# Layer 2's node features begun in layer 1's last batch but one, five of them through the bank of the last batch's weights

**Profiler page.** The page is one execution under the profiler, slowest core; times in us unless marked ns, Lnnn a source line. Parts: engine busy times, 40 slices in busy tenths (PEclk is TensorE's granted clock), DMA queues, the critical chain, the costliest instruction groups (busy, mean ns, idle before and its releaser), DMA issues. The chain is left out here.

```text
span 3060.9 us, 59315 instructions
## 1 busy us (share of the span) xinstructions
PE 2188.7 (72%) x10990; PEld 1793.5 (59%) x10990; DVE 2168.1 (71%) x8175; ACT 1033.2 (34%) x2722; POOL 1874.1 (61%) x1982
## 2 busy tenths in 40 slices
PE   7999991566666666666683566666766666679999
PEld 4666661455556555556572455565665555556668
DVE  6777764677778777777764677777777777777742
ACT  3555550233333333333330233333333333344420
POOL 1222226777777777777657777777777777514433
PEclk9999995777777777777795777777777777789989
DMA  4111114444444444444325444444444444312204
GB/s 145 45 45 45 45 39 139 112 112 113 112 111 112 112 113 112 112 112 112 91 89 151 113 112 112 112 112 111 113 112 112 112 113 112 85 56 66 62 29 141
DMA packets 167522, 303.35 MB, mean 99 GB/s; under 512 B 44371, under 2 KB 110165, under 8 KB 166790
## 3 DMA queue, kind: packets, MB, share of 16 engines
q0 software_dynamic: 84864, 228.80, 28.2%
q1 hardware_dynamic: 80278, 71.66, 7.6%
q10 hardware_dynamic: 2160, 0.86, 0.1%
HBM read 268.07 MB, written 33.08 MB: 98 GB/s over the span
## 5 line engine op out<-in xcount | busy, mean ns | idle before, releaser
L858 POOL DMA_INDIRECT rows<-table,idx_now x1664 | 1580.6, 950 | 506.9 <-issue 480.7
L1297 PE MATMUL p_part<-window,scaled 128*128 128x128 f32 x6656 | 1237.6, 351 | 221.6 <-DVE scaled L1055 139.5
L1297 PEld LDWEIGHTS p_part<-window,scaled 128*128 128x128 f32 x6656 | 1109.1, 254 | 311.8 <-ACT acc L1192 161.2
L1192 ACT ACTIVATE acc<-p_part 128x254 f32 x1664 | 637.2, 383 | 1232.7 <-PE p_part L1297 1140.7
L1055 DVE TENSOR_TENSOR scaled<-rows,p_w 128x512 f32<-128x512 f32 x832 | 565.4, 680 | 58.4 <-ACT fades L1178 58.4
L1065 DVE SCALAR_TENSOR_TENSOR acc<-acc,fades,p_part 128x1 f32 x3328 | 556.0, 208 | 32.9 <-ACT acc L1192 25.1
L1051 DVE TENSOR_TENSOR window<-p_w,rel 128x256 f32<-128x256 f32 x832 | 349.1, 420 | 125.2 <-PE p_part L1297 71.5
L459 POOL DMA_INDIRECT er_start<-fe,start_i x49 | 48.9, 999 | 308.0 <-DVE fe L544 308.0
L1248 PE MATMUL p_e<-ident,el 128*128 128x128 f32 x52 | 20.5, 394 | 283.8 <-ACT el L1168 283.8
L942 DVE TENSOR_TENSOR e<-p_e,er_now 128x128 f32<-128x128 f32 x52 | 15.2, 292 | 252.5 <-PE p_e L1248 252.5
L633 PE MATMUL p_z<-w1a,xnT 128*128 128x512 f32 x392 | 186.6, 598 | 0.5 <-ACT xnT L579 0.5
(11 more groups left out here) (298 smaller groups left out, 2509.4 us busy)
## 6 DMA issues: line engine op xcount, KB each, us to landing
rows<-table,idx_now POOLq DMA_INDIRECT x1664
table<-fe SPq DMA_DIRECT2D x49, 132.0 KB, 1.8
table<-fe_next SPq DMA_DIRECT2D x49, 132.0 KB, 1.9
x_rows<-xm SPq DMA_DIRECT2D x49, 128.0 KB, 1.7
x<-x_rows SPq DMA_DIRECT2D x49, 128.0 KB, 2.2
x<-in_x SPq DMA_DIRECT2D x48, 128.0 KB, 2.1
jx<-in_x SPq DMA_DIRECT2D x48, 128.0 KB, 2.2
out<-y SPq DMA_DIRECT2D x48, 128.0 KB, 1.7
```

What stands on the lines that cost most here:

```text
L858: nc.gpsimd.indirect_dma_start(out=rows[q][:, s, :], out_offset=None, in_=d[f"table{layer}"], in_offset=bass.IndirectOffsetOnAxis(ap=idx_n ...
L1192: A(c.acc[:, :, bass.ds(at[s % 8] + 1, P - 1)], p_part[s % RING][:, 0:2 * P].rearrange("p (a n) -> p a n", a=2)[:, :, 1:P], ACT.Copy).then ...
L1297: m = M(p_part[s % RING][:, a * P:(a + 1) * P], scaled[:, at, s % 2, a * P:(a + 1) * P], window[:, at, s % 2, :], start=True, stop=True)
```

**Timings so far.**

| what | before |
|---|---|
| median of three runs | 3064.25 us |
| profiled execution, its own time | 3063.06 us |
| profiled execution, span of the profile | 3060.9 us |
| busy: TensorE, VectorE, GpSimd, ScalarE | 72%, 71%, 61%, 34% |
| mean granted TensorE clock, share of full speed | 0.809 |
| first and last copy of node features (L883) start | 1546.1 and 1604.9 us |
| scatters of node features (L868), mean of the 49 | 981 ns |

**Task.**

```python
def _gat_layer(h, W, attn_l, attn_r, bias, src, dst):
    feat = (h @ W.T).reshape(-1, H, HID)
    el = einsum('nhd,hd->nh', feat, attn_l)
    er = einsum('nhd,hd->nh', feat, attn_r)
    e = leaky_relu(el[src] + er[dst], NEG_SLOPE)
    a = softmax of e over the edges of one dst
    out = segment_sum(a[:, :, None] * feat[src], dst, num_segments=N)
    return relu(out + bias).reshape(-1, H * HID)
...
h = _gat_layer(h, W1, al1, ar1, b1, src, dst)     # layer 1
h = _gat_layer(h, W2, al2, ar2, b2, src, dst)     # layer 2: feat, el, er of all nodes come first
```

**Modification.** The schedules `RECTIFIED_AT` and `FEATURES_AT` now count 64 steps, over the last two batches (steps 0 to 31 are the last batch but one). A node tile is given the first free step at which its edges are done: one in a step of the batch before, two or one (even or odd steps) in the last batch, none in steps 27 to 29. That gives node tiles 0 to 4 to steps 22 to 26, tiles 5 and 6 to steps 30 and 31, tiles 7 to 42 to the last batch and 43 to 48 to the end. A chunk m of four tiles is rectified in step 4m + 21, and its tiles are taken from step 4m + 22. Tiles 0 to 4 go through `p_w[1]`, the bank in which the last batch's weights will be turned; the turning waits until the fifth has been copied out. The copy of `iota` in that bank moves from column 256 to 384.

```diff
@@ -58,6 +58,11 @@
 def known_below(j, n):
 
     return isinstance(j, int) and j < n
+
+
+def known(j, n):
+
+    return isinstance(j, int) and j == n
 
 
 def a_tile(j):
@@ -681,14 +686,21 @@
     return -(-(E - N + P * (j + 1)) // P)
 
 
+LAST_TWO = ET - 2 * TPB
+TURNED_AT = 27
+FREE_AT = 30
+
 RECTIFIED_AT = {}
 for _m in range(len(NODE_CHUNKS)):
-    _s = max(0, complete_after(4 * _m + 3) + 3 - (ET - TPB))
-    RECTIFIED_AT.setdefault(min(_s, TPB), []).append(_m)
-FEATURES_AT = {t: [] for t in range(TPB + 1)}
+    RECTIFIED_AT.setdefault(min(max(0, complete_after(4 * _m + 3) + 3 - LAST_TWO), 2 * TPB), []).append(_m)
+FEATURES_AT = {t: [] for t in range(2 * TPB + 1)}
+_t = 0
 for _j in range(NT):
-    _s = max(max(0, complete_after(4 * (_j // 4) + 3) + 4 - (ET - TPB)), 1 + 5 * _j // 7)
-    FEATURES_AT[min(_s, TPB)].append(_j)
+    _t = max(_t, complete_after(4 * (_j // 4) + 3) + 4 - LAST_TWO)
+    while _t < 2 * TPB and (TURNED_AT <= _t < FREE_AT or len(FEATURES_AT[_t]) == (1 if _t < TPB or _t % 2 else 2)):
+        _t += 1
+    FEATURES_AT[min(_t, 2 * TPB)].append(_j)
+EARLY = sum(len(FEATURES_AT[t]) for t in range(TURNED_AT))
 
 
 def edges(c, layer):
@@ -749,7 +761,7 @@
         run_sum, full_sum, prob, node_sum = turned_e, e, run_max, node_max
         p_fade = p_carry[:, 320:320 + 2 * TPB]
         wt = [p[:, 0:BP] for p in p_w]
-        iota = [p[:, 256:256 + P] for p in p_w]
+        iota = [p[:, 384:384 + P] for p in p_w]
 
         (idx_ready, prep_by_dve, prep_by_pe, prep_by_act, scaled_ready, mm_done, copied, fixed, cleared) = sems(
             nc, ctx, *(f"{n}_{layer}" for n in ("idx_ready", "prep_by_dve", "prep_by_pe", "prep_by_act", "scaled_ready",
@@ -763,6 +775,13 @@
             fe = [sb(f"fe_next{i}", [P, ROW]) for i in range(HELD_FE)]
             start_i = sb("start_next", [P, NT], I32)
             p_fe = [p_e, p_carry, p_w[0]]
+
+            def bank_of(j):
+                return p_w[1] if j < EARLY else p_fe[(j - EARLY) % 3]
+
+            def step_of(b, s):
+
+                return (b - NB + 2) * TPB + s if isinstance(b, int) and b >= NB - 2 else None
             h_ready, start_ready, fe_done, fe_ready = sems(nc, ctx, "h_ready", "start2_ready", "fe2_done", "fe2_ready")
             stored = sems(nc, ctx, *(f"fe2_stored{i}" for i in range(HELD_FE)))
             scattered = sems(nc, ctx, *(f"er2_scattered{i}" for i in range(HELD_FE)))
@@ -880,7 +899,7 @@
                         dve.wait_ge(stored[j % HELD_FE], 16 * (j // HELD_FE))
                         dve.wait_ge(scattered[j % HELD_FE], 16 * (j // HELD_FE))
                     dve.wait_ge(fe_done, j + 1)
-                    V.tensor_copy(fe[j % HELD_FE][:], p_fe[j % 3][:, 0:ROW]).then_inc(fe_ready, 1)
+                    V.tensor_copy(fe[j % HELD_FE][:], bank_of(j)[:, 0:ROW]).then_inc(fe_ready, 1)
 
                 def slice_weights():
 
@@ -1103,15 +1122,16 @@
                             fix(old + 1, of[0], of[1] + 1, at[u + 1])
                         for step in steps.get(2 * p + 1, ()):
                             step()
-                        if layer == 1 and not ahead:
-                            for j in FEATURES_AT.get(2 * p - 2, []) + FEATURES_AT.get(2 * p - 1, []):
+                        t = step_of(b, 2 * p - 2) if layer == 1 else None
+                        if t is not None:
+                            for j in FEATURES_AT.get(t, []) + FEATURES_AT.get(t + 1, []):
                                 features(j)
                     if not ahead:
                         at = bases(ET - 2, 2)
                         fix(ET - 2, q, TPB - 2, at[0])
                         fix(ET - 1, q, TPB - 1, at[1])
                         if layer == 1:
-                            for t in range(TPB - 2, TPB + 1):
+                            for t in range(2 * TPB - 2, 2 * TPB + 1):
                                 for j in FEATURES_AT[t]:
                                     features(j)
 
@@ -1194,8 +1214,8 @@
                           ACT.Copy).then_inc(copied, 1)
                         if s in steps:
                             steps[s]()
-                        if layer == 1 and not ahead:
-                            for m in RECTIFIED_AT.get(s, ()):
+                        if layer == 1 and step_of(b, s) is not None:
+                            for m in RECTIFIED_AT.get(step_of(b, s), ()):
                                 rectify(m)
 
                 act.sem_inc(copied, RING)
@@ -1208,7 +1228,7 @@
                 batch(NB - 2, 0, True)
                 batch(NB - 1, 1, False)
                 if layer == 1:
-                    for m in RECTIFIED_AT[TPB]:
+                    for m in RECTIFIED_AT.get(2 * TPB, ()):
                         rectify(m)
 
             @block.tensor
@@ -1232,12 +1252,15 @@
 
                 def features(j):
                     pe.wait_ge(h_ready, j // 4 + 1)
-                    if j < 3:
+                    if j < EARLY:
+                        if j > 0:
+                            pe.wait_ge(fe_ready, j)
+                    elif j < EARLY + 3:
                         pe.wait_ge(prep_by_act, by_act(NB - 1, "fades"))
                     else:
                         pe.wait_ge(fe_ready, j - 2)
                     for k in range(2):
-                        m = M(p_fe[j % 3][:, 0:ROW], c.acc[:, k, j * P:(j + 1) * P], c.gext2[:, k, :], start=k == 0,
+                        m = M(bank_of(j)[:, 0:ROW], c.acc[:, k, j * P:(j + 1) * P], c.gext2[:, k, :], start=k == 0,
                               stop=k == 1)
                     m.then_inc(fe_done, 1)
 
@@ -1274,6 +1297,8 @@
                     def turn():
                         pe.wait_ge(prep_by_dve, by_dve(b, "weight"))
                         pe.nop(nofuse=True)
+                        if layer == 1 and known(b, NB - 1):
+                            pe.wait_ge(fe_ready, EARLY)
                         T(wt[q], weight[:], c.ident[:]).then_inc(prep_by_pe, 1)
 
                     def fades_():
@@ -1299,8 +1324,8 @@
                         m.then_inc(mm_done, 1)
                         if s in steps:
                             steps[s]()
-                        if layer == 1 and not ahead:
-                            for j in FEATURES_AT.get(s, ()):
+                        if layer == 1 and step_of(b, s) is not None:
+                            for j in FEATURES_AT.get(step_of(b, s), ()):
                                 features(j)
 
                 pe.sem_inc(mm_done, HELD)
@@ -1315,7 +1340,7 @@
                 batch(NB - 2, 0, True)
                 batch(NB - 1, 1, False)
                 if layer == 1:
-                    for j in FEATURES_AT[TPB]:
+                    for j in FEATURES_AT[2 * TPB]:
                         features(j)
```

**After the run.** The edit hardly moved the run time (+0.42%).

| what | before | after |
|---|---|---|
| median of five runs each | 3062.24 us | 3076.39 us |
| ratio, with its 95% interval | | 1.0042 (1.0031 to 1.0053) |
| profiled execution, its own time | 3063.06 us | 3070.43 us |
| profiled execution, span of the profile | 3060.9 us | 3068.3 us |
| mean granted TensorE clock | 0.809 | 0.812 |

What follows compares the result with a forecast made beforehand. The end of layer 1 was taken to move only with TensorE's last edge matmul, behind an unchanged scatter tail. The sum 5 - 6.2 + 6.7 - 1 gave 4.5 us more: 3068 us, range 3061 to 3074 us.

Steps and rivals of the forecast that it cites:

- the later start of the last batch: Batch before the last: first tile's rectification wait, five VectorE copies and the turning's wait start the last batch 5 us later.
- the added waits for rectifications: Last batch, chunks 5 to 10: five more waits of 1.33 us for ScalarE's rectification add 6.7 us.
- The scatters set the end: End of layer 1: the same nine GpSimd scatters, 1.27 us each, follow the last edge tile, so the tail keeps its length.
- Seven tiles off the last batch: Last batch on TensorE: seven node tiles leave, at 0.89 us each, taking away 6.2 us.
- the rectifications no longer piled up at its start: Start of the last batch: rectifications no longer piled up there take off about 1 us.
- The forecast for the last batch: Last batch's length: stays about as long as it was, from -6.2 + 6.7 - 1 us.
- the fifth copy ahead of the turning: Before the last batch: the turning waits for VectorE's fifth copy, made about 2 us after the weights.
- The rival: Waits fall into TensorE's idle time, so 6.2 us come off less about 2 us of copies: 3060 us; no separate chance given.

Runs made afterwards that it cites:

- the run with both edits: Changed kernel with the first five tiles' copies reading SBUF, no bank waits, and rectifications from the fifth chunk one step sooner; ratio to before 0.9979, stretch 74.56 us.

**Why the prediction was wrong.**

I forecast 3068 us, a slowdown too small to matter, in a range of 3061 to 3074 us; it was 3076.39 us. The direction was right. Two steps of the sum failed: the later start of the last batch, put at 5 us, was 9.3 us, because the waits of each early node tile for the copy of the one before it were left out; and the added waits for rectifications, put at 6.7 us, cost 8.4 us.

The main cause of the outcome is the last batch's schedule of rectifications. Each chunk of four node tiles is asked for by TensorE one step after ScalarE rectifies it, with no node tile in between, and TensorE's matmuls run in program order, so the edge tiles behind stand as well. When ScalarE alone was moved one step ahead and all else of the change was kept, the stretch at the end of layer 1 went from 90.85 to 80.82 us (79.69 us before the change), and the kernel's ratio to the one before from 1.0042 to 1.0005 (0.9996 to 1.0015). That is 10.0 us, against 11.2 us by which the change lengthened the stretch. The Trainium skill, PSUM — Partial Sum Buffer, section Engine vs sequencer instructions, says that matmuls start and complete in program order; the trace agrees, with edge tiles held for 1.33 us behind a node tile.

The sum of the stretch can be laid out from the runs. With rectifications one step sooner and the first five tiles' copies reading SBUF, so that nobody waits for the bank (those tiles' features are then not the right ones), seven tiles are moved and neither kind of wait is there: 79.69 to 74.56 us, a gain of 5.1 us, and 0.9979 of the time before. Put the handing over of the one bank back: plus 6.3 us, to 80.82 us. Put the waits for rectifications back: plus 10.0 us, to 90.85 us. One such wait, 1.6 us, was in the kernel before as well; so it is in the gain of 5.1 us, and of the 10.0 us the change added 8.4 us. With the five early tiles left in the last batch and the rectifications one step sooner the stretch was 78.66 us: the five saved 4.1 us where nobody waited for the bank (74.56 us), and with the handing over they lost 2.2 us (80.82 us).

Point by point:

- The scatters set the end, and the tail behind the last edge matmul keeps its length. Right: 12.88 and 12.89 us.
- Seven tiles off the last batch are worth 6.2 us. Nearly right: with the tiles moved and neither kind of wait, the last batch (from ScalarE's copy of its first edge tile to the last edge matmul) went from 55.75 to 47.73 us, 8.0 us less, of which 1.6 us are the old wait. That leaves 6.4 us for the seven tiles and for the rectifications no longer piled up at its start, together put at 7.2 us. It also started 2.9 us later, the early tiles' own cost, which makes the 5.1 us.
- Rectification waits: five more of 1.33 us, 6.7 us, less about 1 us. The number of waits and their length were read rightly (six waits of 1.33 us are in the trace), the cost was not. A wait of 1.33 us lengthened its period by 1.60 us, and a seventh chunk waited 0.45 us: 10.0 us in all, 8.4 us more than before. The forecast for the last batch was half a microsecond less than before (-6.2 + 6.7 - 1); it went from 55.75 us (1541.37 to 1597.12) to 57.64 us (1551.27 to 1608.91), 1.9 us more.
- The last batch starts 5 us later. This is the step that failed most. By ScalarE's copy of its first edge tile, counted from the ends matmul, it started 9.3 us later (1541.37 less 1530.31 is 11.06 us; 1551.27 less 1530.95 is 20.32 us). I had priced the fifth copy ahead of the turning, at about 2 us behind the weights, and one rectification wait. The fifth copy began 5.2 us behind the weights (1545.30, 1540.10). I had left out that a single bank makes every early tile wait for the copy of the one before it, and that the copy's place in VectorE's program decides when it comes: one stood behind the reciprocal and the weights, and TensorE waited 2.96 us for it. With those waits taken out, the turning came 8.51 us behind the ends matmul in place of 14.73 us.
- The rival, that the waits fall into idle time and the kernel takes 3060 us, was wrong for this kernel; only with both kinds of wait taken out did it come out at 0.9979 of before.

4.3 us of the error in the stretch are the start of the last batch, 2.4 us the last batch itself. The stretch grew by 11.2 us and the medians differ by 14.2 us; both are inside the interval of 9.5 to 16.2 us, and what makes the difference between them stays open.

The Trainium skill, PSUM — Partial Sum Buffer, section PSUM bank collisions raise a hardware error, asks for guarding by bank and quadrant and not by address. The turning writes columns 0 to 127 and the copies read 0 to 263, so here even the columns meet, and by that rule other columns would not have freed the bank. No run here shows a collision.

**What to carry to other kernels.**

When work is filled into an engine that runs in program order, price each new item by its wait and not only by its length: here an item whose operand was made one step earlier held up everything behind it, and a stall shown as 1.33 us cost 1.60 us. Before moving work to another stage, look at the distance between producer and consumer in engine time: here one step sooner on the producer was worth 10.0 us, more than the whole move of seven tiles (5.1 us at most). A single buffer between two engines costs, per item, the time until the reader's program reaches the copy; with five items beside a preparation chain that was 6.3 us, more than the 4.1 us that the items saved.

**What was not expected of the hardware.**

Two executions with the same early tiles differed in the granted clock at the same place. In the run without the bank's handing over it was 0.50 to 1535 us, and the first node tile took 2.13 us; in the run with both edits it was 0.80 over 1530 to 1535 and 1.00 from there, and its first took 1.16 us. TensorE had stood nearly idle between 1515 and 1520 in both (0.13 and 1.16 us busy). The turning came at 10.76 us in the one and 8.51 us in the other. A stretch of some 10 us can be off by 2 us on that account alone, and it should be compared with the clock of the same stretch beside it.

The profile of the kernel before has such a place too, behind its turning:

```profile
1537.93 4.17 PE L1297 MATMUL p_part<-window,scaled 128*128 128x128 f32 x20
```

The clock was 0.50 from 1539 to 1542, where TensorE was busy throughout. In the kernel without the five early tiles and with the sooner rectifications, whose turning follows the same 2.66 us of idle time, it stayed at 1.00. So the 79.69 us of before, and with them every difference to before in the table, carry an uncertainty. By an estimate it is about 0.6 us: VectorE had scaled the last batch's first edge tile by 1539.97, the tile takes 0.61 us at the full clock and its copy by ScalarE starts some 0.1 us later, at 1540.7, and it started at 1541.37. The differences between the kernels after the change do not hang on it.
